# Folding a setup program into the tokenizer of a one-core ViT tower kernel

**Trace summary.** How to read it: one execution, slowest core, us unless ns; L and a number is a source line. 1 busy time by engine, 2 the same in 40 slices (tenths; PEclk the granted TensorE clock), 3 DMA queues, 4 the chain that set the end, 5 groups by cost and what they waited for, 6 DMA issues and landing times. The chain is left out here.

```text
span 2851.2 us, 63467 instructions
## 1 busy us (share of the span) xinstructions
PE 2551.2 (89%) x20845; PEld 805.1 (28%) x20845; DVE 1128.2 (40%) x3735; ACT 2437.0 (85%) x3221; POOL 542.3 (19%) x584
## 2 busy tenths in 40 slices
PE   1299979999999999999999999999999999999773
PEld 0155512222222222222222222222222222222352
DVE  7399601222233233333433333333333334333387
ACT  0266679999999999999999999999989999999521
POOL 1311100111100112222112222112222221122254
PEclk9999989999999999999999999999999999999755
DMA  3477630000013221222133221121332221222253
GB/s 105 99 213 228 206 91 24 29 30 25 26 54 78 73 61 51 58 61 56 50 76 86 59 61 51 54 56 56 83 78 59 62 57 48 55 63 58 74 125 73
DMA packets 253114, 210.30 MB, mean 74 GB/s; under 512 B 137224, under 2 KB 245384, under 8 KB 252264
## 3 DMA queue, kind: packets, MB, share of 16 engines
q1 hardware_dynamic: 228280, 184.64, 23.3%
q0 software_dynamic: 15136, 12.91, 2.1%
q10 hardware_dynamic: 9360, 8.52, 1.0%
HBM read 113.82 MB, written 100.71 MB: 75 GB/s over the span
## 5 line engine op out<-in xcount | busy, mean ns | idle before, releaser
L1400 ACT ACTIVATE probs<-p_scores 128x896 f32<-128x896 f32 x2688 | 2217.2, 1013 | 67.6 <-PE p_scores L1252 62.5
L1270 PE MATMUL p_mixed<-probs,stage_v 128*9 128x448 f32 x10752 | 1269.8, 544 | 13.6 <-DVE mixed L1441 11.1
L1252 PE MATMUL p_scores<-stage_q,stage_k 64*128 64x448 bf16 x5376 | 812.4, 358 | 49.7 <-ACT probs L1400 16.6
L1252 PEld LDWEIGHTS p_scores<-stage_q,stage_k 64*128 64x128 bf16 x5376 | 203.5, 93 | 1071.2 <-ACT probs L1400 967.5
L1112 POOL DMA_INDIRECT sorted_tokens<-x_token_major,sorted_rows x216 | 204.9, 949 | 1019.2 <-DVE sorted_rows L1579 961.7
L1618 DVE COPY tile_turned<-p_side 64x128 f32<-64x128 f32 x253 | 71.6, 283 | 673.2 <-PE p_side L1321 443.2
L1270 PEld LDWEIGHTS p_mixed<-probs,stage_v 128*9 128x9 f32 x10752 | 160.3, 88 | 347.6 <-issue 174.6
L1441 DVE COPY mixed<-p_mixed 128x448 f32<-128x448 f32 x112 | 69.6, 621 | 294.1 <-PE p_mixed L1270 293.2
L1093 POOL DMA_INDIRECT expert_rows<-sorted_tokens,sorted_rows x152 | 142.7, 939 | 60.2 <-issue 45.4
L1101 POOL TENSOR_TENSOR block_out<-block_out,gamma 112x256 f32<-112x256 f32 x19 | 13.7, 723 | 655.9 <-DVE block_out L1508 655.9
L529 PE MATMUL p_h<-padded_and_a_row_on,tok_w 128*64 128x448 f32 x224 | 96.3, 552 | 26.6 <-ACT padded_and_a_row_on L608 26.6
(11 more groups left out here) (264 smaller groups left out, 2168.3 us busy)
## 6 DMA issues: line engine op xcount, KB each, us to landing
tile_weights<-expert_weights SPq DMA_DIRECT2D x257, 128.0 KB
sorted_tokens<-zeros SPq DMA_DIRECT2D x28, 920.0 KB, 4.2
mixed_rows<-mixed SPq DMA_DIRECT2D x112, 224.0 KB, 2.3
stage_q<-q_rows SPq DMA_DIRECT2D x112, 112.0 KB, 2.2
tile_tokens<-sorted_tokens SPq DMA_DIRECT2D x322, 32.0 KB
sorted_tokens<-tile_outputs SPq DMA_DIRECT2D x322, 32.0 KB
tile_weights<-expert_weights ACTq DMA_DIRECT2D x65, 128.0 KB
stage_k<-k_rows SPq DMA_DIRECT2D x16, 392.0 KB, 5.0
```

Of the source, the lines that this page charges most:

```text
L1252: m = mm(p_sc[u % AHEAD][:, h, 0:CH], kst[p][at, u * P:u * P + P], qst[p][at, :], start=True, stop=True)
L1270: m = mm(p_mx[o32:o32 + HD + 1, 0:CH], vst[p][:, h, t, :], probs[:, t % RING, h, :], start=(r == 0), stop=(r == ROUNDS - 1))
L1400: a(probs[:, u % RING], p_sc[u % AHEAD][:, :, 0:CH], ACT.Exp).then_inc(e_rdy, 1)
```

**Timings so far.**

- median of three runs: 2854.53 us (2852.58 to 2855.71)
- profiled execution, its own time: 2853.04 us
- its span in the trace: 2851.2 us
- busy in the span: PE, ACT, DVE, POOL: 2551.2, 2437.0, 1128.2, 542.3 us
- first 200 us: L274, comparison for the high one-hots: 3.5 us, once
- first 160 us: an image load of 448 KB, from issue to landing: 5.7 us (median of 4)
- L608, ScalarE's copies of the first image: 2 of 2824 ns, first starts at 118.81 us

**Reference program.**

```python
def _L0_tok_ref(x, W1, b1, W2, b2, W3, b3):
    t = _unfold3x3(x)                       # [4, 3136, 576]
    h1 = jax.nn.relu(jnp.einsum('bld,dc->blc', t, W1) + b1)
    s = jax.nn.sigmoid(jnp.einsum('blc,cd->bld', h1, W2) + b2)
    return jnp.einsum('bld,dc->blc', t * s, W3) + b3

def _L0_attn_ref(x, edge_index, edge_attr, Wq, bq, Wk, bk, Wv, bv, Wo, bo, We, be):
    ...
    scores = jnp.einsum('bihd,bjhd->bhij', q, k) / jnp.sqrt(jnp.asarray(hd, x.dtype))
    eb = edge_attr @ We + be
    col_bias = jnp.zeros((H, N), x.dtype).at[:, edge_index[1]].set(eb.T)
    attn = jax.nn.softmax(scores + col_bias[None, :, None, :], axis=-1)
    out = jnp.einsum('bhij,bjhd->bihd', attn, v).reshape(B, N, D)
    return out @ Wo + bo

h = _L0_tok_ref(x, ...)
h = _layernorm(h + _L0_attn_ref(h, ...), axis=-1)
h = _layernorm(h + _L0_ffn_ref(h, ...), axis=-1)
```

**Change tried.** The setup program is removed and its work placed in the tokenizer's program. The edges are compared, counted and reduced in 13 groups of at most 10 columns, one group in each of 13 of chunks 1 to 15; the gather is issued in chunks 16 to 21, the bias computed in chunks 22 and 23, turned in chunks 24 to 27 and stored in chunk 26. SyncE loads the first image and W1, ScalarE loads the other weights by blocks of taps and scales them. The padded buffers are cleared at their borders only. The first image is copied in three pieces by VectorE and GpSimd; later images are copied in pieces by ScalarE and GpSimd in place of VectorE. The constant rows are written after chunk 4's stores, the expert weights after chunk 2's. The tile of zeros is a quarter as large and each fill reads it four times.

```diff
+TAP_BLOCKS = ((slice(0, 64), slice(0, 3), slice(0, 3)), (slice(0, 64), slice(3, 5), slice(6, 9, 2)),
+              (slice(64, 128), slice(0, 3), slice(3, 6)), (slice(64, 128), slice(3, 4), slice(7, 8)))
...
+        HOTS = 4
+        onelo = [sb(f"one_hot_lo{i}", [P, PER, P], BF16) for i in range(HOTS)]
+        onehi = [sb(f"one_hot_hi{i}", [P, PER, KT], BF16) for i in range(HOTS)]
+        wthi = [sb(f"weighted_hi{i}", [P, PER, KT, 2], BF16) for i in range(HOTS)]
+        keyi = sb("key_bits", [P, PER * W], I32)
...
+        FIRST_ROWS = ((0, 16), (16, SPLIT_ROWS), (SPLIT_ROWS, HW))
+        HOTS_IN = {0: (0, 1, 2), 1: (3,), 3: (4,), 4: (5,), 6: (6,), 8: (7, 8), 10: (9,), 12: (10,), 13: (11,), 14: (12,)}
+        COUNT_IN = {1: 0, 2: 1, 3: 2, 5: 3, 6: 4, 7: 5, 9: 6, 10: 7, 11: 8, 12: 9, 13: 10, 14: 11, 15: 12}
+        GATHER_IN = {16: (0, 4), 17: (4, 8), 18: (8, 12), 19: (12, 16), 20: (16, 20), 21: (20, KT)}
+        BIAS_AT = 22
+        TURN_AT = BIAS_AT + 2
+        TURNS = 8
+        def pieces(it):
+            if it >= TOTAL - NCH:
+                return []
+            if it < NCH:
+                return [[], [0], [1], [2], [3], [4, 5], [6]][it]
+            return [it]
...
                 load(0, 0, SPLIT_ROWS)
+                by_tap = io["L0_tok_W1"].rearrange("(c t) m -> c t m", t=K * K)
+                for at, slots, taps in TAP_BLOCKS:
+                    sp.dma_start(k.w1[at, slots, :], by_tap[:, taps, :]).then_inc(w1_in, 16)
+                sp.dma_start(k.b1[:], io["L0_tok_b1"].unsqueeze(1)).then_inc(w1_in, 16)
                 load(0, SPLIT_ROWS, HW)
...
+                sp.wait_ge(pad_dve, 6)
+                sp.wait_ge(pad_pool, 2)
+                load(1, 0, SPLIT_ROWS)
...
+                sp.wait_ge(pad_dve, 9)
+                sp.wait_ge(pad_pool, 3)
+                load(1, SPLIT_ROWS, HW)
...
+                def expert_weights():
+                    sp.dma_start(k.d_w[:, :, 0:C], io["L0_ffn_w2"]).then_inc(moe_in, 16)
...
+                def constant_rows():
+                    for d_rows, name, width in ((k.d_q, "c_q_rows", NP), (k.d_k, "c_k_rows", N)):
+                        sp.dma_start(slots_of(d_rows)[:, :, BIAS_SLOT:SLOTS, :].rearrange("h d s n -> h d (s n)"),
+                                     io[name].unsqueeze(0).to_broadcast([B * H, HD, 2 * width])).then_inc(written, 16)
...
-                    sp.dma_start(fill_rows[:, it * FILL:it * FILL + FILL], k.zero[:]).then_inc(filled, 16)
+                    sp.dma_start(fill_rows[:, it * FILL:it * FILL + FILL], k.zero[:].unsqueeze(1).to_broadcast(
+                        [P, FILL_PARTS, FILL // FILL_PARTS])).then_inc(filled, 16)
...
-                    if b + 2 < B and c in (SPLIT_ROWS // 8 - 1, NCH - 1):
-                        sp.wait_ge(pad_next, (it + 1) * 4)
+                    if b + 2 < B and c in (SPLIT_ROWS // 8, NCH - 1):
+                        sp.wait_ge(next_pool, 2 * pieces_done(it))
+                        sp.wait_ge(next_act, 2 * pieces_done(it))
                         load(b + 2, *((0, SPLIT_ROWS) if c < NCH - 1 else (SPLIT_ROWS, HW)))
+                    if it == 2:
+                        expert_weights()
+                    if it == 4:
+                        constant_rows()
+                    if it == TOTAL - 2:
+                        sp.wait_ge(written, 32)
+                        sp.wait_ge(rowed, 4)
+                        for i in range(B):
+                            sp.dma_start(slots_of(k.d_k)[i * H:i * H + H, 0:3, BIAS_SLOT, :],
+                                         bias_rows[:, 0:N]).then_inc(bias_out, 16)
...
+                    edges = slice(0, PADW, PADW - 1)
+                    clear(g.memset(pad_row[i][0:C, edges, :], 0.0))
+                    clear(g.memset(pad_row[i][C:P, HW:PADW, :], 0.0))
...
+                    g.tensor_copy(dst, image[at, FIRST_ROWS[i][0]:FIRST_ROWS[i][1], :]).then_inc(pad_pool, 1)
+                def weigh(j):
+                    n = min(PER, EC - j * PER)
+                    pool.wait_ge(hot_rdy, 2 * j + 2)
+                    if j >= HOTS:
+                        pool.wait_ge(counted, j - HOTS + 1)
+                    for r in range(2):
+                        g.tensor_scalar(wthi[j % HOTS][:, 0:n, :, r], onehi[j % HOTS][:, 0:n], weight[:, r:r + 1], None,
+                                        ALU.mult).then_inc(weighed, 1)
+                def pad_pieces(it):
+                    for c in pieces(it):
...
+                clear(g.memset(k.w1[C:P, NSLOT - 1, :], 0.0))
...
+                g.memset(k.values[:, :, 0:KT - 1, HD], 1.0).then_inc(ones, 1)
+                for i in range(2):
...
+                    g.memset(k.values[i * TAIL:i * TAIL + TAIL, i::2, KT - 1, HD], 1.0).then_inc(ones, 1)
+                pool.wait_ge(ones, 4)
+                g.memset(k.zero[:], 0.0).then_inc(zero_set, 1)
+                clear_borders(1)
+                first_image(2)
+                pool.wait_ge(cleared, 16)
+                pool.wait_ge(edges_in, 48)
                 for it in range(TOTAL):
-                    low_part(it)
+                    pad_pieces(it)
...
+                        weigh(j)
...
+                        if t == 0:
+                            pool.wait_ge(indexed, 1)
+                        g.indirect_dma_start(
+                            attr[:, t, :], None, io["L0_attn_edge_attr"],
+                            bass.IndirectOffsetOnAxis(ap=edge[:, t:t + 1], axis=0)).then_inc(attrs, 16)
+                    if it:
+                        low_part(it - 1)
+                    if it == BIAS_AT:
+                        pool.wait_ge(bmax_own, 1)
+                        g.partition_all_reduce(gmax[:], bmax[:], P, bass.bass_isa.ReduceOp.max).then_inc(bmax_all, 1)
+                low_part(TOTAL - 1)
                 pool.wait_ge(bone, 1)
                 nc.gpsimd.partition_all_reduce(bmx_all[:], bmx[:], C, bass.bass_isa.ReduceOp.max).then_inc(ball, 1)
...
+                    if it + 1 in COUNT_IN:
+                        pe.wait_ge(taken, COUNT_IN[it + 1] + 1)
+                    if turned_tiles(it + 1):
+                        pe.wait_ge(rowed, it + 2 - TURN_AT)
...
+                def count_edges(it):
...
+                    if it >= 2:
+                        pe.wait_ge(v_rdy, value_ops(it - 2))
+                    if j:
+                        pe.wait_ge(taken, j)
+                    pe.wait_ge(hot_rdy, 2 * j + 2)
+                    pe.wait_ge(weighed, 2 * j + 2)
+                    for c in range(n):
+                        m = mm(p_tv[:, c * W:c * W + W], onelo[j % HOTS][:, c, :],
+                               wthi[j % HOTS][:, c].rearrange("p h r -> p (h r)"), start=True, stop=True)
+                    m.then_inc(counted, 1)
...
+                pe.wait_ge(cleared, 7)
+                pe.wait_ge(w1_in, 80)
...
@@ -587,6 +608,10 @@
                     if it:
                         queries_keys(it - 1)
                     for s in range(NSLOT):
+                        if s == 1 and it in COUNT_IN:
+                            count_edges(it)
+                        if s == 1 and turned_tiles(it):
...
-                act.wait_ge(img_in[0], 32)
-                act.wait_ge(img_in[1], 32)
-                act.wait_ge(zero_pool, 1)
-                for dst, at in shifted(0, 0, HW)[0:2]:
-                    a(dst, image[at], ACT.Copy).then_inc(pad_act, 1)
+                act.dma_start(w2raw[0:C, :], io["L0_tok_W2"]).then_inc(act_in, 16)
+                act.dma_start(w2raw[C:P, :], io["L0_tok_W2"]).then_inc(act_in, 16)
...
+                for at, slots, taps in TAP_BLOCKS:
+                    act.dma_start(k.w3[at, slots, :], by_tap[:, taps, :]).then_inc(act_in, 16)
...
+                act.wait_ge(cleared, 10)
+                act.wait_ge(act_in, 208)
+                raw_taps = w2raw[:].rearrange("p (c t) -> p t c", t=K * K)
+                for at, slots, taps in TAP_BLOCKS:
+                    a(k.w2[:, slots, at], raw_taps[:, taps, :], ACT.Copy).then_inc(prep, 1)
+                    a(k.b2[at, slots], b2raw[at, taps], ACT.Copy, scale=0.5).then_inc(prep, 1)
...
+                    if it % NCH == NCH - 1:
+                        pad_pieces(it)
...
                         gate_tanh(it, s)
                     if it:
                         high_part(it - 1)
+                    if it % NCH < NCH - 1:
+                        pad_pieces(it)
...
-                def pad_piece(it):
-                    b, c = divmod(it, NCH)
-                    if c == 0:
-                        dve.wait_ge(img_in[0], b * 32 + 64)
-                        dve.wait_ge(h_sum, max(it, 0))
-                    if c == SPLIT_ROWS // 8:
-                        dve.wait_ge(img_in[1], b * 32 + 64)
-                    for dst, at in shifted(b + 1, c * 8, 8):
-                        v.tensor_copy(dst, image[at, c * 8:c * 8 + 8, :]).then_inc(pad_next, 1)
...
+                def first_image(i):
```

(223 more changed lines are left out.)

244 lines of the change are left out of this document (79 added, 165 removed).

**After the run.** The edit saved 1.7% of the run time.

The kernel after the change takes 2803.59 us (2801.1 to 2805.56), beside 2854.22 us for the kernel before on the same chip. The ratio is 0.9826, 95% interval 0.9814 to 0.9838: 51 us are gained. The forecast was 2768 us, in a range of 2748 to 2796. The direction was right and the size was not: 86 us were forecast, and the time lies outside the range. (The profiled executions took 2853.04 and 2805.56 us, 47.5 us apart; what is read from the traces adds up to that.)

A forecast was written before the change was run, and what follows sets the result against it. It took TensorE's 8 us per tokenizer chunk as the bound, outrun by VectorE in chunks with both a count and a one-hot: 2854.5 - 112 + 15 + 8 + 3 = 2768 us, range 2748 to 2796.

The forecast's parts named there:

- the start of the stage: Tokenizer: with setup moved under the chunks, the first gate matmul starts at 18 us, not 130.73, so about 112 us go.
- what comes back: Tokenizer chunks: losses set against the gain, 15 us for edge work, 8 us for constants, 3 us for the pipeline's start.
- its term of 15 us: Chunks 0 to 15: VectorE, with count and one-hot 9.1 us a chunk, outruns TensorE's 8 us; 15 us added.
- the prediction's own rule: Edge-work chunks: only VectorE's work beyond TensorE's 8 us a chunk costs time; ScalarE's padding copies and GpSimd's fit.
- its term of 8 us: Tokenizer: constant q and k rows share the queue of the double-buffered tiles' q and k stores; stall of 8 us.
- 3 us for the start of the pipeline: Start of the tokenizer's chunk pipeline: 3 us added to the time.
- The opposite side: Tokenizer: stores queued behind constants and expert weights hold every chunk to 12 us, about 2860 us in all; slower 0.01.

The follow-up runs named there:

- four further kernels with all thirteen groups: The changed kernel with constant rows in eight pieces, 2782.52 us; weighing one chunk later on GpSimd, 2788.09; weighing on VectorE, 2806.83; weighing on VectorE plus eight pieces, 2792.56.

**Why the prediction was wrong: right at the start of the stage, too small in what comes back.**

An interval here is the time from ScalarE's first take of one chunk's hidden values to its first take of the next chunk's; before the change all of them took 7.4 to 8.5 us.

**The main cause of the time.** Removing the setup program brought the tokenizer's first gate matmul 109.6 us forward. The work that moved under the tokenizer's chunks gave 65 us of that back ahead of the fused phase, so that phase started 44.6 us earlier; it was itself 2.9 us shorter. That makes 47.5 us between the two profiled executions; the medians are 51 us apart. The two large parts of the 65 us are the edge work, 30 us in 14 chunk intervals (with one group of edges in place of thirteen these intervals fell from 141.8 to 117.7 us), and one stall of 17 us behind a burst of constants (with the same bytes in eight pieces the interval fell from 25.9 to 9.5 us and the kernel took 2782.5 us, 19 us less).

**The start of the stage: right.** The first gate was put at 18 us, about 112 us earlier; it came at 21.1 us, 109.6 us earlier.

**The edge work: the step that failed is its term of 15 us; it measured 30.** The prediction let the edge work cost only what VectorE's work in a chunk (9.1 us, in chunk 0 over 10) exceeds TensorE's 8 us by, and said that ScalarE and GpSimd fit. VectorE as the engine that this work loads most was right. Three things were missed.
- The durations. Work per group was put at about 3.5 us; the six instructions of a group measured 4.2 (1.50 + 0.44 + 0.67 + 0.72 + 0.68 + 0.19). The rest of a chunk's work was put at 5.6 us; with one group of edges VectorE was busy for 5.15 to 5.29 us in the chunks without edge work. These two nearly cancel. But the gated taps, five in a chunk, had 0.62 us before and 0.71 after. VectorE's instructions grow when GpSimd's run beside them: the gated tap at 93.68 us took 1.15 us beside a GpSimd subtraction of 1.49, and its neighbours 0.62; with the weighing taken off GpSimd the mean was 0.67, and with one group of edges 0.63. The Trainium skill, page "SBUF — State Buffer", section "Who interferes with whom", says that a VectorE instruction with two SBUF inputs contends with a GpSimd instruction that reads SBUF. The trace agrees: both inputs of the gated tap are in SBUF, and it ended 0.48 us after the subtraction did.
- The amount that comes of them. VectorE's busy time beyond the length that each interval had before sums to 18.0 us, so the prediction's own rule gives 18 us with the measured durations, in place of 15.
- The waits for the other engines and for transfers, and TensorE's own added work, which were put at nothing. They go with the other 12 us, in which VectorE was idle in intervals that were long all the same. The three longest waits: TensorE waited 4.7 us for an image copy of GpSimd (interval 13, 15.3 us long, VectorE idle for 4.2 of it), and ScalarE waited 3.6 us for a k store and 3.4 us for an image load (intervals 6 and 7). And in five intervals TensorE was busy throughout, and they took 43.5 us instead of 40.2: it has the 128 count matmuls as well, 5.7 us of its time.

Taking the three waits away did not shorten the sum. With the weighing (two multiplications of a group's one-hots) one chunk later on GpSimd, TensorE's wait for the copy was 0.5 us and the two waits of ScalarE did not come, but VectorE was busier in other intervals and the 14 together kept 141.0 us. With the weighing moved to VectorE they took 148.5 us, though GpSimd had 34 us less to do. VectorE was busy for 99.3 us before, then 129.1, 130.9 and 138.4 us in these three kernels, for 111.4, 141.8, 141.0 and 148.5 us of intervals: more work on VectorE lengthens them by nearly its amount, and less work on GpSimd does not shorten them. This holds for the sum only; in single intervals of the kernel after the change VectorE was idle for 0.3 to 4.2 us. It ends where TensorE's 8 us are the longer: with one group of edges VectorE was busy for 78.8 of 117.7 us. How much of the 24 us is due to TensorE's own count matmuls is not shown; no run takes them out alone.

**The constants: the mechanism was right, its term of 8 us was mis-sized; the stall measured 17 us, and taking it away gave 19.** The prediction saw the queue and the double-buffered tiles, but its 8 us were not worked out from a wait. The trace shows the chain: ScalarE, which works in order, waited 17.9 us for the store of two chunks ago, the next chunk's hidden values stood behind that on ScalarE, and TensorE waited 14.5 us for them. TensorE's granted clock was 0.63 on average in that stretch; it was 1.00 from 106 to 112 us, and 0.50 from 114 to 124 us, while TensorE waited. The Trainium skill, page "DMA: Bandwidth & Descriptors", section "Queues, rings and completion order", says that each DMA engine takes the descriptors of a queue in the order of its ring. The trace agrees: the constant k rows landed 24.8 us after their issue, at about 118 us, and the k store issued behind them, the one that ScalarE waited for, only at 122.8 us.

**What the prediction left out.** It had 3 us for the start of the pipeline, and the first interval took 7.4 us in both kernels. It had nothing for the rest of the stage: the five intervals in which the bias is computed and turned grew by 8.9 us, the gather's by 2.3 us, and the hand-over to the fused phase by 6.2 us. With the weighing one chunk later, and with one group of edges, the five took 44.1 and not 49.1 us, and a wait of 3.6 us for a k store was gone; neither edit touches these chunks, and why it went is not shown. The rest and the hand-over (four bias stores, then three q stores that took 4.95 us to issue) are read from the trace; no run took them apart.

**The opposite side.** A rise to 12 us in every chunk did not come: outside the stall and the first interval the intervals were 8.0 to 15.3 us.

**What to carry to other kernels.**

Work moved under a stage is free only as far as the engine that gets it has idle time in that chunk. Here VectorE had been idle for about 0.7 us of most chunks and was given more than it was relieved of, so 29.8 us of added busy time came with 30.4 us of added time. In the four further kernels with all thirteen groups the two sums lay within about 2 us of each other as well, though which chunks were long changed with the order on the other engines. Size such a move chunk by chunk, take the durations with the neighbours that will run beside them, and follow each in-order wait that it adds. Large stores that are not urgent go into a shared queue in pieces: the same 6.3 MB cost 19 us in one burst, and in eight pieces the interval of the stall was 1 us longer than before the change (9.5 to 8.5 us).

**What the runs showed of the hardware.**

- A small job took three times as long on GpSimd as on VectorE: two multiplications of a 128x250 bf16 tile took GpSimd 1.43 us each and VectorE 0.476 us each. One multiplication of 128x3200 took VectorE 2.007 us in the kernel before, which is 0.157 us per 250 elements.
- Moving that job off GpSimd did not spare VectorE as a whole: the gated taps fell from 706 to 665 ns, but the comparison of 128x1280 rose from 1500 to 1661 ns and that of 128x250 from 439 to 808. At 44.16 us one of the former took 1.84 us beside an image copy of GpSimd that took 1.82; the next such copy, at 55.67 us, took 0.56.
- A burst of stores stops its own issuer as well: SyncE needed 10.75 us for three issues that take 1.9 us with a short queue.
